# Constants made in the twelfth group, mixed modes stored as whole rows, kept modes loaded on two queues

**Trace summary.** How to read it: one execution, slowest core, us unless ns; L and a number is a source line. 1 busy time by engine, 2 the same in 40 slices (tenths; PEclk the granted TensorE clock), 3 DMA queues, 4 the chain that set the end, 5 groups by cost and what they waited for, 6 DMA issues and landing times.

```text
span 970.8 us, 19536 instructions; the slowest of 8 cores (961.8 to 970.8 us)
## 1 busy us (share of the span) xinstructions
PE 790.3 (81%) x8340; PEld 658.0 (68%) x8340; DVE 503.5 (52%) x690; ACT 577.2 (59%) x695; POOL 298.2 (31%) x196
## 2 busy tenths in 40 slices
PE   3539896220796998899999998887998899999996
PEld 1215445110432997899999997532997899999995
DVE  0011321000287475577777774197565577777775
ACT  0102113110275993788888884366984888888883
POOL 0000000000000000577777775000000677777774
PEclk9859897675699898899999998898998999999999
DMA  8949779805295685055555557594674145455555
GB/s 257 323 153 294 259 250 316 281 17 177 60 324 166 270 315 175 23 174 171 149 160 171 156 151 241 165 315 173 281 314 142 44 153 173 142 165 170 159 171 175
DMA packets 59061, 188.64 MB, mean 194 GB/s; under 512 B 9696, under 2 KB 11872, under 8 KB 53856
## 3 DMA queue, kind: packets, MB, share of 16 engines
q1 hardware_dynamic: 55296, 169.27, 54.1%
q10 hardware_dynamic: 3680, 18.12, 5.9%
HBM read 119.47 MB, written 67.90 MB: 193 GB/s over the span
## 4 chain that ended last, share of the span: by engine, by line
PE 64%; DMA 5%; DVE 3%; ACT 2%; issue 2%; ACTq 0%; SPq 0%; DVEq 0%
PE psum L696 13%; PE psum L721 13%; PE psum L712 12%; PE psum L681 11%; PE psum L703 6%; PE psum L632 4%; PE psum L642 2%; DMA gathered<-x_conv 2%; PE psum L617 2%; DMA kept<-mixed_modes 1%; DMA xin<-x_conv 1%; ACT image L733 1%; DVE along_w L915 1%; ACT along_w L798 1%; DVE resid L862 1%
## 5 line engine op out<-in xcount | busy, mean ns | idle before, releaser
L833 POOL TENSOR_TENSOR soft<-soft,sign 128x1024 f32<-128x1024 f32 x64 | 137.4, 2147 | 657.7 <-ACT soft L802 657.7
L522 POOL TENSOR_TENSOR freq<-soft 128x512 f32<-128x512 f32 x128 | 160.6, 1275 | 5.0
L721 PE MATMUL psum<-wht_full,along_h 128*128 128x128 f32 x1024 | 133.7, 285 | 8.5 <-DVE along_h L937 8.5
L721 PEld LDWEIGHTS psum<-wht_full,along_h 128*128 128x128 f32 x1024 | 127.6, 199 | 9.9 <-issue 9.6
L696 PEld LDWEIGHTS psum<-wht_full,gathered 128*128 128x128 f32 x992 | 130.6, 202 | 5.2
L696 PE MATMUL psum<-wht_full,gathered 128*128 128x128 f32 x992 | 130.1, 286 | 0.0
L712 PE MATMUL psum<-wht_full,freq 128*128 128x128 f32 x1024 | 126.7, 277 | 0.1
L681 PE MATMUL psum<-mix,image 128*128 128x128 f32 x1024 | 119.6, 281 | 5.8 <-ACT image L733 5.1
L681 PEld LDWEIGHTS psum<-mix,image 128*128 128x128 f32 x1024 | 118.9, 198 | 6.3 <-issue 5.2
L712 PEld LDWEIGHTS psum<-wht_full,freq 128*128 128x128 f32 x1024 | 121.0, 194 | 0.5 <-issue 0.4
L909 DVE TENSOR_TENSOR soft<-psum,thr 128x1024 f32<-128x1024 f32 x64 | 78.4, 1225 | 74.5 <-ACT psum L794 74.5
(11 more groups left out here) (67 smaller groups left out, 794.5 us busy)
## 6 DMA issues: line engine op xcount, KB each, us to landing
image<-x_modes SPq DMA_DIRECT2D x16, 2048.0 KB, 16.2
resid<-normed SPq DMA_DIRECT2D x126, 256.0 KB, 3.9
y<-resid SPq DMA_DIRECT2D x63, 512.0 KB, 4.6
normed<-image SPq DMA_DIRECT2D x12, 2048.0 KB, 7.0
xin<-x_conv SPq DMA_DIRECT2D x40, 512.0 KB, 8.4
image<-mode_w ACTq DMA_DIRECT2D x8, 2048.0 KB, 31.9
gathered<-x_conv SPq DMA_DIRECT2D x8, 512.0 KB, 9.6
sign<-x_conv SPq DMA_DIRECT2D x8, 512.0 KB, 8.3
```

The lines of the kernel that those rows point to most:

```text
L522: engine.tensor_tensor(freq[:, i % 2, s], part[:, :, 0], part[:, :, 1], op).then_inc(freq_made, 1)
L721: mm = pe.matmul(psum[:, bank + o, W * r + P * s:W * r + P * s + P], along_h[:, s, o, r::2], k["wht_full"][:, :], start=True, stop=True)
L833: pool.tensor_tensor(part, part, sign[:, i % 2, :], ALU.mult).then_inc(soft_made, 1)
```

**Timings so far.**

| | before |
|---|---|
| timed, median of 3 | 973.4 us |
| profiled execution, time | 972.71 us |
| profiled execution, span of the slowest core | 970.8 us |
| PE (matmul) busy | 790.3 us, 81% |
| ACT busy | 577.2 us, 59% |
| DVE busy | 503.5 us, 52% |
| DMA packets, bytes | 59061, 188.64 MB |
| DMA packets under 512 B | 9696 |

**Task.**

```python
# layer 0, a Fourier layer; x is (16, 64, 256, 256), float32
x_ft = rfft2(x)
top = einsum('bixy,ioxy->boxy', x_ft[:, :, :16, :16], w1)
bot = einsum('bixy,ioxy->boxy', x_ft[:, :, H-16:, :16], w2)
x_spec = irfft2(out_ft)              # out_ft is zero but for top and bot
h = gelu(x_spec + conv_w @ x + conv_b + x)
x = group_norm(h) * gn_w + gn_b      # 32 groups of 2 channels
# layer 1, Walsh-Hadamard
f = fwht(fwht(x, -1), -2)
f = einsum('oc,bchw->bohw', quaternion(w_r, w_i, w_j, w_k), f)
f = sign(f) * maximum(abs(f) - T, 0)
x = ifwht(ifwht(f, -1), -2) + x
```

**Modification.** The constants are made after the copies of group 12 and not after those of group 1. `mixed_modes` has another layout: a store takes whole rows of 256 elements (1 KB) from 12 partitions and 4 modes, so that there are 32 stores in place of 64. The five early loads of x are issued after the sixth of eight rounds of stores and not after the last. The kept modes of an image are loaded by 8 transfers and not by 4, in pieces of two runs of 64 elements (256 bytes each); for the first image they are issued at the end of `modes`, half by SyncE and half by ScalarE, and no longer at the start of `images` by ScalarE.

```diff
+def load_kept(queue, t, mixed_dram, b, halves):
+    kept = t["kept"].rearrange("q j r (y v) o -> q j r y (v o)", y=2)
+    run = 2 * HALF_O
+    for h in halves:
+        for times_i in range(2):
+            to = slice(HALF * h + NX * times_i, HALF * h + NX * times_i + NX)
+            for y in range(2):
+                row = 2 * (3 * b + 1 - times_i) + y
+                at = run * (2 * h + y)
+                queue.dma_start(kept[to, :, :, y], mixed_dram[:, :, row:row + 3:2, at:at + run]
+                                ).then_inc(t["kept_in"], 16)
...
-    STORES = TILES * YP
+    STORES = TILES
+    X_AFTER = NX // STORED - 3
...
                 for j in range(TILES):
-                    for y in range(YP):
-                        first = NY * j + y
-                        m = YP * HALF_O
-                        to = mixed_dram[j, STORED * n:STORED * n + STORED, :, :, m * y:m * y + m]
-                        got = mixed[n % len(mixed)][first:first + ROWS_OUT - YP + 1:YP].rearrange(
-                            "k q (h y m) -> k q h y m", h=2, y=YP)
-                        sp.dma_start(to.rearrange("q h k m -> k q h m"), got[:, :, :, y]
-                                     ).then_inc(mode_stored[n % len(mixed)], 16)
-            for n in range(X_EARLY):
-                sp.dma_start(t["xin"][:, n].rearrange("p f q -> p (f q)"), a["x_conv"][0, n]).then_inc(t["x_in"][n], 16)
+                    sp.dma_start(mixed_dram[STORED * n:STORED * n + STORED, j].rearrange("q m e -> m q e"),
+                                 mixed[n % len(mixed)][NY * j:NY * j + ROWS_OUT]
+                                 ).then_inc(mode_stored[n % len(mixed)], 16)
+                if n == X_AFTER:
+                    for i in range(X_EARLY):
+                        sp.dma_start(t["xin"][:, i].rearrange("p f q -> p (f q)"), a["x_conv"][0, i]
+                                     ).then_inc(t["x_in"][i], 16)
             for n in range(len(mixed)):
                 sp.wait_ge(mode_stored[n], 16 * STORES * (NX // STORED // len(mixed)))
+            load_kept(sp, t, mixed_dram, 0, (0,))
...
# the end of ScalarE's program in modes
+            for n in range(len(mixed)):
+                act.wait_ge(mode_stored[n], 16 * STORES * (NX // STORED // len(mixed)))
+            load_kept(act, t, mixed_dram, 0, (1,))
...
# VectorE's program in modes
             for g in range(groups):
                 copy_transposed(g)
-                if g == 1:
+                if g == per_image + 4:
                     make_constants()
...
-        KEPT_LOADS = 4
+        KEPT_LOADS = 8
...
-        def load_kept(queue, b):
-            for h in range(2):
-                for times_i in range(2):
-                    to = slice(HALF * h + NX * times_i, HALF * h + NX * times_i + NX)
-                    first_product = 3 * b + 1 - times_i
-                    queue.dma_start(kept[to].rearrange("q j r a o -> q j (r a o)"),
-                                 mixed_dram[:, :, h, first_product:first_product + 2].rearrange(
-                                     "j q k m -> q j (k m)")).then_inc(kept_in, 16)
...
# SyncE's program in images, between the images
-                    load_kept(sp, b + 1)
+                    load_kept(sp, k, mixed_dram, b + 1, (0, 1))
...
# the start of ScalarE's program in images
-            load_kept(act, 0)
...
-        mixed_modes = nc.dram_tensor("mixed_modes", [TILES, NX, 2, 3 * batch, YS * HALF_O], FP32, kind="Internal").ap()
+        mixed_modes = nc.dram_tensor("mixed_modes", [NX, TILES, 2 * 3 * batch, YS * C], FP32, kind="Internal").ap()
```

More of the change, by code:

```diff
@@ L443, in images @@
         x_in = k["x_in"]
-        kept_in = sem("kept_in")
+        kept_in = k["kept_in"]
         full = [sem(f"slot{n}_full") for n in range(SLOTS)]
@@ L952, in build @@
             "x_in": [ctx.enter_context(nc.semaphore(f"x_in{n}")) for n in range(X_BUFS)],
+            "kept_in": ctx.enter_context(nc.semaphore("kept_in")),
             "image": sb("image", [P, HL * W]),
```

**Forecast.** The stretch before the first inverse-transform matmul, bound by constants, stores and kept loads, sets the gain: its start falls from 245.5 to near 196 us, 49 us earlier, some perhaps lost; 973.4 - 48 = 925 us, range 912 to 940.

**Outcome.** The kernel now needs 4.6% less time.

The kernel takes 928.1 us (median of 4 runs, 926.19 to 930.87) against 973.22 us before: a ratio of 0.9543, with a 95% interval of 0.951 to 0.9576, so 45.1 us less. It lies within the forecast range of 912 to 940 us, 3.1 us above its middle.

A forecast was written before the change was run, and what follows sets the result against it.

The forecast's parts named there:

- What bounds the kernel there: The 245.5 us ahead of the first inverse-transform matmul: what follows keeps its time, so the start's gain is the kernel's.
- The constants: VectorE's wait until 62.7 us: with constants moved, mode weights in near 171 us instead of 190, gain about 19 us.
- The stores under saturated transfers: Store issues cost 1.64 us each while the mode weights saturate the transfers, 0.75 us each after that.
- Half as many stores: Half as many store issues, begun at 138 us: some 20 by 171, four more by 174, last eight by 184.
- Early x loads ahead of the last stores: Five early x loads, 3 us, before the last stores; behind their 2.6 MB the last store lands at 187 us.
- The kept loads: Kept loads, 231.1 to 245.5 us before: with x mostly gone, 8 loads on two queues land in about 9 us.

**Why the prediction was right.**

The main cause is twofold, and each half was run by itself. With the constants alone moved from behind the second group to behind the thirteenth the kernel took 952.09 us (ratio 0.9799): VectorE no longer holds up the groups for a small constant that it waited for until 62.7 us, and the last mode weight lands at 169.3 us in place of 188.9 (means over the cores, as below). With all the rest of the change alone it took 944.53 us (ratio 0.9728), and the larger part of that is the form of the stores. Before, once the weights are in at 190.6 us on the slowest core, SyncE still has 48 of its 64 store issues to make, at 0.69 us each and 35.9 us in all, before the kept modes can be loaded. After, from the last weight to the issue of the kept loads it is 16.4 us in place of 39.3. With the old stores and the old form of the kept loads put back into the changed kernel, it was 39.7 us again, and the first inverse-transform matmul came at 214.9 us instead of 194.9.

- **What bounds the kernel there.** The prediction said that all that follows the first inverse matmul keeps its length, so that the gain at that start is the gain of the kernel. It came 47.6 us earlier (242.5 to 194.9) and the kernel is 45.1 us faster. Some 2 us go in the rows stage right behind it: from the first inverse matmul to the first convolution it is 13.0 us before and 14.8 after.
- **The constants.** Said to be worth about 19 us, with the last weights in at 171 us in place of 190. They were in at 172.6 in place of 188.9, and the constants alone were worth 19.8 us of time. The transfers no longer run dry at 58 to 71 us. The mode products start at 144.3 us on the slowest core, where 138 was said.
- **The stores under saturated transfers.** This step failed. It said that an issue costs 1.64 us while the weights fill the transfers, because the first 16 issues took 26.2 us before. That is a mean of unlike things:

```profile
L192 SPq DMA_DIRECT2D mixed_modes<-rows x9: 677/687/892, 165.0 to 171.0; - x9
L192 SPq DMA_DIRECT2D mixed_modes<-rows x3: 4671/5016/6225, 171.7 to 181.5; - x3
```

The first nine issues took 0.69 us each (median) with the transfers just as full, the next three took 15.9 us together, and the last four of the 16 took 0.68 to 0.98 us. After the change the first 8 took 4.00 us in that very state. What the saturation delays is the landing: ScalarE, with its four buffers full, waited for the first store until 168.16 us, 19.7 us after that store's round began to be issued. With 32 stores in pieces of 512 bytes the stalls came back, 15 to 21 us on each core, and the start, at 193.5 us, was no later.
- **Half as many stores.** This step failed too. It took the 0.75 us of an issue as fixed and the gain as that of the halved number. With 64 stores from the same 12 partitions an issue took 0.38 us, and the start moved by 1.6 us only (4.9 us counted from the last weight to the kept issue). With 64 stores from every second partition, six of them, an issue took 0.687 us, as before the change, and the start moved by 15.6 us. Both write the same 24 pieces of 1 KB in a transfer. So what counts is that an issue became cheap when it takes twelve neighbouring partitions; that there are half as many brings little more.
- **Early x loads ahead of the last stores.** Said to put the last landing at 187 us; it was near 191.9 on the slowest core. The issues were cheaper than said, but the sum had nothing for the waits between them: SyncE stood from 172.0 to 177.4 us because ScalarE waited for stores of the second round, which landed at 175.8 us. With the x loads issued last the start was at 194.6 us, no different.
- **The kept loads.** Said to take 9 us in place of 14.4 once x is out of their way; they took 6.6 us on the slowest core. With x beside them again they took 13.2 us in the mean, where the changed kernel has 5.9, so the sharing was the cause. Small pieces did no harm: with the old kept loads in pieces of 1 KB it was 4.9 us. That they go out earlier and on two queues moves the start by 5.4 us but the time by 1.5 us, within the uncertainty.

That the sum came so near is in part luck: issues priced too high stood in for waits that it left out. What remained of the misses were opposite in sign, the last landing 5 us late and the kept loads 2.4 us short, so that on the slowest core the start came at 198.5 us where 196 was said (245.5 before).

**What to carry to other kernels.**

A wait for small, late constants belongs behind the work that does not need them: here one wait in VectorE's program emptied the whole input stream for two slices and cost 20 us of 973. When many small transfers queue up one behind another, read the median time of one issue, and its longest, before you count them: here the mean of the first 16 was 1.64 us, the median 0.69 us, and the difference was three stalled issues. A transfer of 1 KB pieces from twelve neighbouring partitions was issued in 0.38 to 0.52 us (medians by core), and one from six, every second one, in 0.687 us, though it held the same pieces. Stalls of an issue that lie while the transfers are full anyway cost nothing here; the issues left over when they become free cost their full time. A large load that is needed soon costs its own length in front of a short urgent one or beside it; moving it between the two places brings nothing.

**What the runs showed of the hardware that was not expected.**

- The issue of a store did not grow in step with its pieces: 24 pieces of 1 KB took 0.687 us from every second partition, and 48 of 256 bytes the same, but 24 of 1 KB took 0.38 us from twelve neighbouring ones. From twelve, 96 pieces of 512 bytes took 0.43 and 0.59 us (medians of the stores out of `rows` and out of `cols`) and 192 of 256 bytes 0.57 and 0.69 us, with single issues that stalled for up to 7.0 and 20.0 us. A store of six partitions left 6 packets of 4 bytes in the queue and one of twelve left 12. Whether the step between the partitions, that between the rows written or their number (6 or 12) makes the issue dear stays open.
- While the mode weights fill the transfers at about 325 GB/s, stores of 48 KB issued at 148.5 us let their buffer go at 168.2 us. With the mode weights in, the last stores, issued until 187.0 us behind five loads of x, had landed by 191.9 us.
- When the kept modes land sooner after the later stage begins, TensorE stands for 3.03 us (2.4 to 4.1 over the cores) after its first 176 inverse matmuls, put down to "issue" and to no engine, where it stood 1.28 us (1.2 to 1.6) before. With the kept loads issued at the start of the later stage, on one queue, it stood 0.7 to 1.7 us. What this wait is was not tried.
